# A GRU by sweeps with a mixture of experts: 16-bit gate tensors, and another order of loads and start-up work

**Profile.** The page is one execution under the profiler, slowest core; times in us unless marked ns, Lnnn a source line. Parts: engine busy times, 40 slices in busy tenths (PEclk is TensorE's granted clock), DMA queues, the critical chain, the costliest instruction groups (busy, mean ns, idle before and its releaser), DMA issues.

```text
span 71.3 us, 1887 instructions; the slowest of 8 cores (70.7 to 71.3 us)
## 1 busy us (share of the span) xinstructions
PE 66.1 (93%) x566; PEld 56.3 (79%) x566; DVE 56.9 (80%) x238; ACT 52.7 (74%) x221; POOL 9.5 (13%) x20
## 2 busy tenths in 40 slices
PE   5978799999999989999999999999999999999960
PEld 5964477787876756899999999999978888668950
DVE  0024989999999999999999999999992699987630
ACT  0718599999999999999999999999833595260000
POOL 6319600100000000000000000000007970000000
DMA  0570384000000000000000000000000000000031
GB/s 0 124 258 7 69 339 171 0 9 0 0 0 9 0 0 0 0 0 0 5 9 0 0 5 0 0 0 0 9 0 0 5 0 0 0 0 0 9 108 39
DMA packets 1342, 2.10 MB, mean 29 GB/s; under 512 B 284, under 2 KB 1204, under 8 KB 1332
## 3 DMA queue, kind: packets, MB, share of 16 engines
q1 hardware_dynamic: 1044, 1.74, 7.6%
q10 hardware_dynamic: 288, 0.24, 1.1%
HBM read 1.71 MB, written 0.26 MB: 28 GB/s over the span
## 4 chain that ended last, share of the span: by engine, by line
PE 59%; DVE 19%; issue 7%; DMA 6%; ACT 5%; DVEq 0%
PE bank L324 36%; PE bank L492 10%; DVE state_round L770 7%; DVE reset_round L762 6%; DMA w_in_sb<-w_in 6%; DVE update L766 6%; PE bank L554 5%; PE bank L547 3%; PE bank L531 1%; PE bank L503 1%; ACT cand L646 1%; ACT z_gate L643 1%; ACT r_round L640 1%; PE bank L385 1%; ACT cand L634 1%
## 5 line engine op out<-in xcount | busy, mean ns | idle before, releaser
L766 DVE SCALAR_TENSOR_TENSOR update<-z_gate,cand 128x128 f32<-128x128 f32 x60 | 16.6, 279 | 1.5 <-ACT cand L634 0.8
L646 ACT ACTIVATE cand<-bank 128x128 f32<-128x128 f32 x56 | 15.8, 282 | 1.1 <-PE bank L324 0.8
L324 PE MATMUL bank<-state_full,w_rec_sb 128*128 128x128 f32 x96 | 16.0, 289 | 0.0
L643 ACT ACTIVATE z_gate<-bank 128x128 f32<-128x128 f32 x56 | 15.9, 285 | 0.0
L770 DVE TENSOR_TENSOR_SCAN state_round<-z_gate,update 128x129 f16<-128x129 f32 x32 | 13.5, 426 | 0.0
L324 PE MATMUL bank<-state_round,w_rec_round 128*128 128x128 f16 x60 | 12.5, 221 | 0.8 <-DVE state_round L770 0.2
L324 PEld LDWEIGHTS bank<-state_full,w_rec_sb 128*128 128x128 f32 x96 | 12.5, 190 | 0.4
L324 PE MATMUL bank<-x_round,w_in_round 128*128 128x256 f16 x44 | 11.3, 274 | 0.7 <-ACT w_in_round L626 0.7
L324 PE MATMUL bank<-ones_round,bias_diagonal 128*128 128x256 f16 x44 | 11.5, 273 | 0.3 <-POOL bias_diagonal L996 0.3
L324 PE MATMUL bank<-reset_full,w_rec_sb 128*128 128x128 f32 x56 | 11.3, 283 | 0.2
L770 DVE TENSOR_TENSOR_SCAN state_full<-z_gate,update 128x129 f32<-128x129 f32 x24 | 10.1, 420 | 0.0
(11 more groups left out here) (100 smaller groups left out, 104.3 us busy)
## 6 DMA issues: line engine op xcount, KB each, us to landing
moe_w<-w_moe SPq DMA_DIRECT2D x1, 968.0 KB
x_sb<-x_t SPq DMA_DIRECT2D x2, 128.0 KB, 4.2
w_in_sb<-w_in ACTq DMA_DIRECT2D x1, 195.0 KB, 4.3
w_rec_sb<-w_rec SPq DMA_DIRECT2D x1, 192.0 KB, 4.3
out_t<-out_sb SPq DMA_DIRECT2D x1, 128.0 KB, 1.8
out_t<-out_sb SPq DMA_DIRECT2D x2, 64.0 KB, 1.7
small_sb<-small ACTq DMA_DIRECT2D x1, 34.5 KB, 4.5
sel_sb<-selectors SPq DMA_DIRECT2D x1, 24.0 KB
```

Source lines behind the costliest of these rows:

```text
L324: return pe.matmul(dst, lhs, rhs, start=start, stop=stop, skip_group_check=True)
L643: return act.activation(z_gate[:, b:b + count, 1:SLOT], by_row(bank_of(Z, b, count)), ACT.Sigmoid)
L646: return act.activation(row_tokens(cand, b, count), bank_of(H, b, count), ACT.Tanh)
L766: return dve.scalar_tensor_tensor(out=update[:, b:b + count, 1:SLOT], in0=z_gate[:, b:b + count, 1:SLOT], scalar=1.0, in1=by_row(row_token ...
```

**Timings so far.**

| | before |
|---|---|
| time, median of 3 runs | 73.04 us (72.91 to 75.81) |
| profiled execution | 73.15 us, span of the slowest core 71.3 us |
| granted clock, all cores | 1.000 |
| PE busy | 66.1 us (93%) |
| DVE busy | 56.9 us (80%) |
| ACT busy | 52.7 us (74%) |
| POOL busy | 9.5 us (13%) |
| chain that ended last | PE 59%, DVE 19%, issue 7%, DMA 6%, ACT 5% |

**Reference program.**

```python
def step(H, xs):
    xz, xr, xh = xs
    Z = jax.nn.sigmoid(xz + H @ Whz.T + bhz)
    R = jax.nn.sigmoid(xr + H @ Whr.T + bhr)
    H_tilda = jnp.tanh(xh + R * H @ Whh.T + bhh)
    H_new = Z * H + (1.0 - Z) * H_tilda
    Y = H_new @ Whq.T + bhq
    return (H_new, Y)
...
s = sigmoid(x_flat @ router_w.T + t_bias); top 2 of s + router_bias; gates = s_sel / sum
out = (silu(x @ sw1.T) * (x @ sw3.T) @ sw2.T + sum_e combine_e * gelu(x @ rw1_e) @ rw2_e) / 3
x = x + out
```

**Change tried.**

- Z gate, candidate and weighed candidate of the first and the 16-bit sweeps go to 16-bit tensors (z_round, cand_round, update_round; the data of the first and the last begin at element 2), which weighing and scan then read.
- Loads: the R columns of the input weights are a transfer of their own on the SP queue; the rest of them, now with the condition (initial state), comes first on ACT's queue and the second half of x behind it; the small constants come after the recurrent weights.
- The bias diagonals are made by VectorE before its first weighing, no longer by GpSimd.
- Both exact candidate inputs and their high parts are computed before the item loop; subtractions, low parts and exact gates are spread over other items.
- Waits that another wait implies are left out (the Z wait before the weighing, one of two before the reset product, cand_low from the second full sweep on).
- Before the experts, the router matmul of sequence 0 comes ahead of the warming matmuls, of which there are 6 instead of 10.

```diff
-EXACT_CAND = {4: 0, 6: 1}
-KEEP_HIGH = {6: 0, 8: 1}
-SUBTRACT_HIGH = {8: 0, 9: 1}
-KEEP_LOW = {9: 0, 11: 1}
-EXACT_GATE = dict(zip((10, 11, 12, 14, 18, 20, 22, 26), GATE_PIECES))
-KEEP_GATE = dict(zip((17, 19, 21, 25, 29, 31, 32, 33), GATE_PIECES))
+SUBTRACT_HIGH = {4: 0, 6: 1}
+KEEP_LOW = {8: 0, 9: 1}
+EXACT_GATE = dict(zip((10, 11, 12, 14, 18, 22, 26, 28), GATE_PIECES))
+KEEP_GATE = dict(zip((17, 21, 25, 27, 29, 31, 32, 33), GATE_PIECES))
-WARM_UP, WARM_WAIT, WARM_TURN = 72, 6, 10
+WARM_UP, WARM_WAIT, WARM_TURN = 72, 6, 6
...
+        z_round = sb("z_round", [P, B, ROUND_SLOT], F16)
+        cand_round = sb("cand_round", [P, N], F16)
+        update_round = sb("update_round", [P, B, ROUND_SLOT], F16)
...
+        def z_of(item):
+            return z_gate if is_full(item) else z_round[:, :, 1:1 + SLOT]
+        def cand_of(item):
+            return cand if is_full(item) else cand_round
+        def update_of(item):
+            return update if is_full(item) else update_round[:, :, 1:1 + SLOT]
...
# sync
-            sp.dma_start(tokens(x_sb, 1), tokens(x_t, 1)).then_inc(x_loaded[1], 16)
+            sp.dma_start(w_in_sb[:, 0:Z * P], w_in[:, 0:Z * P]).then_inc(w_in_r_loaded, 16)
             sp.dma_start(w_rec_sb[:, :], w_rec).then_inc(w_rec_loaded, 16)
             sp.wait_ge(w_rec_loaded, 16)
+            sp.dma_start(small_sb[:, :], small).then_inc(small_loaded, 16)
...
# tensor
             pe.wait_ge(w_in_h_rounded, 1)
             add_input(H, 0).then_inc(first_done, 1)
-            pe.wait_ge(w_in_r_rounded, 1)
-            add_input(R, 0)
             keep_warm(banks[6], WARM_WAIT)
             pe.wait_ge(x_rounded, 2)
             add_input(Z, 1).then_inc(first_done, 1)
             add_input(H, 1).then_inc(first_done, 1)
+            pe.wait_ge(w_in_r_rounded, 1)
+            add_input(R, 0)
             add_input(R, 1)
...
             add_bias(R, 1)
+            for c in range(CHUNKS):
+                exact_cand_input(c)
             pe.wait_ge(diagonal_ready, H + 1)
             first_biases(0)
...
-                if item in EXACT_CAND:
-                    exact_cand_input(EXACT_CAND[item])
...
+                    router(turn, 0, (0,))
                     keep_warm(banks[2], WARM_TURN)
-                router(turn, 0)
+                router(turn, 0, range(1 - turn, CB))
...
# scalar
-            act.dma_start(w_in_sb[:, :], w_in).then_inc(w_in_loaded, 16)
-            act.dma_start(small_sb[:, :], small).then_inc(small_loaded, 16)
+            act.dma_start(w_in_sb[:, Z * P:], w_in[:, Z * P:]).then_inc(w_in_loaded, 16)
+            act.dma_start(tokens(x_sb, 1), tokens(x_t, 1)).then_inc(x_loaded[1], 16)
...
+            for c in range(CHUNKS):
+                keep_high(c)
             for item in range(B, ITEMS + 2):
...
-                    if item in KEEP_HIGH:
-                        keep_high(KEEP_HIGH[item])
...
# vector
+            for gate in range(GATES):
+                dve.tensor_scalar(bias_diagonal[:, gate * P:(gate + 1) * P], ident_bf[:, :], bias_sum[:, gate:gate + 1], None, ALU.mult).then_inc(diagonal_ready, 1)
...
-            def weigh_cand(b, count=1):
-                return dve.scalar_tensor_tensor(out=update[:, b:b + count, 1:SLOT], in0=z_gate[:, b:b + count, 1:SLOT], scalar=1.0,
-                                                in1=by_row(row_tokens(cand, b, count)), op0=ALU.subtract, op1=ALU.mult)
-            def scan_states(b, out):
-                return dve.tensor_tensor_scan(out[:, b, 0:SLOT], z_gate[:, b, :], update[:, b, :], 0.0, ALU.mult, ALU.subtract)
+            def weigh_cand(b, z, data, out, count=1):
+                return dve.scalar_tensor_tensor(out=out[:, b:b + count, 1:SLOT], in0=z[:, b:b + count, 1:SLOT], scalar=1.0,
+                                                in1=by_row(row_tokens(data, b, count)), op0=ALU.subtract, op1=ALU.mult)
+            def scan_states(b, z, data, out):
+                return dve.tensor_tensor_scan(out[:, b, 0:SLOT], z[:, b, 0:SLOT], data[:, b, 0:SLOT], 0.0, ALU.mult, ALU.subtract)
...
             def weigh_of(item):
-                dve.wait_ge(z_done, item + 1)
                 dve.wait_ge(cand_done, item + 1)
-                weigh_cand(item % B).then_inc(update_done, 1)
+                weigh_cand(item % B, z_of(item), cand_of(item), update_of(item)).then_inc(update_done, 1)
             def reset_of_item(item):
-                dve.wait_ge(r_done, r_swept(item))
-                dve.wait_ge(state_done, item - B + 1)
+                if keeps_reset(item):
+                    dve.wait_ge(state_done, item - B + 1)
+                else:
+                    dve.wait_ge(r_done, r_swept(item))
```

More of the change, by code:

```diff
@@ L73 @@
 W_END = W_ROUTER_T + E
-S_COND = 0
-S_BHQ = S_COND + B
+S_BHQ = 0
 S_RBIAS = S_BHQ + 1
@@ L84 @@
 W_BIAS_REC = W_BIAS_IN + GATES
-W_IN_END = W_BIAS_REC + GATES
+W_COND = W_BIAS_REC + GATES
+W_IN_END = W_COND + B
 def gru_moe_program(nc: bass.Bass, x_t, w_in, w_rec, w_moe, small, selectors, out_t):
@@ L182, in gru_moe_program @@
         all_rows = [banks[gate * CHUNKS] for gate in range(GATES)]
-        small_loaded, w_in_loaded, w_rec_loaded, moe_loaded = sem("small_loaded"), sem("w_in_loaded"), sem("w_rec_loaded"), sem("moe_loaded")
+        small_loaded, w_in_loaded, w_in_r_loaded, w_rec_loaded, moe_loaded = sem("small_loaded"), sem("w_in_loaded"), sem("w_in_r_loaded"), sem("w_rec_loaded"), sem("moe_loaded")
         x_loaded = [sem(f"x_loaded{c}") for c in range(CHUNKS)]
@@ L412, in seed_cand @@
                 if full:
-                    pe.wait_ge(cand_low, chunk_of(item) + 1)
+                    if item < FULL_ITEM:
+                        pe.wait_ge(cand_low, chunk_of(item) + 1)
                     seed_exact_cand(chunk_of(item))
@@ L497, in read_out, with router @@
                 add(by_row(out_ps[c]), weights(W_Q), rows(state_end, c, 1, SLOT), stop=True).then_inc(y_done, CB)
-            def router(turn, c):
-                for n in range(CB):
+            def router(turn, c, only=range(CB)):
+                for n in only:
                     b = c * CB + n
@@ L504, in router @@
                                    skip_group_check=True)
-                mm.then_inc(scores_done, 1)
+                if CB - 1 in only:
+                    mm.then_inc(scores_done, 1)
             def shared_hidden(turn, c, n):
@@ L629, in first_z @@
                 act.wait_ge(first_done, in_order(Z, c))
-                act.activation(z_gate[:, b:b + count, 1:SLOT], by_row(bank_of(Z, b, count)), ACT.Sigmoid, bias=bias_of(Z)).then_inc(z_done, count)
+                act.activation(z_of(b)[:, b:b + count, 1:SLOT], by_row(bank_of(Z, b, count)), ACT.Sigmoid, bias=bias_of(Z)).then_inc(z_done, count)
             def first_cand(c, b, count):
                 act.wait_ge(first_done, in_order(H, c))
-                act.activation(row_tokens(cand, b, count), bank_of(H, b, count), ACT.Tanh, bias=bias_of(H)).then_inc(cand_done, count)
+                act.activation(row_tokens(cand_of(b), b, count), bank_of(H, b, count), ACT.Tanh, bias=bias_of(H)).then_inc(cand_done, count)
             def bank_of(gate, b, count):
@@ L640, in r_gate, with z_gates, candidates @@
                 return act.activation(row_tokens(out, b, count), bank_of(R, b, count), ACT.Sigmoid)
[L642 to L646, removed]
+            def z_gates(b, out, count=1):
+                return act.activation(out[:, b:b + count, 1:SLOT], by_row(bank_of(Z, b, count)), ACT.Sigmoid)
+            def candidates(b, out, count=1):
+                return act.activation(row_tokens(out, b, count), bank_of(H, b, count), ACT.Tanh)
             def refill(gate, item):
@@ L683, in _ @@
                     act.wait_ge(h_pre, swept(item - 2))
-                    candidates((item - 2) % B).then_inc(cand_done, 1)
+                    candidates((item - 2) % B, cand_of(item - 2)).then_inc(cand_done, 1)
                     refill(Z, item - 2)
@@ L696, in _ @@
                     act.wait_ge(z_pre, swept(item))
-                    z_gates(item % B).then_inc(z_done, 1)
+                    z_gates(item % B, z_of(item)).then_inc(z_done, 1)
             def scores(turn, c):
@@ L745, in _ @@
             dve.memset(z_gate[:, :, 0:1], 0.0)
+            dve.memset(z_round[:, :, 1:2], 0.0)
             def round_x(c):
@@ L752, in _ @@
             dve.wait_ge(w_in_loaded, 16)
-            dve.tensor_tensor(bias_sum[:, :], w_in_sb[:, W_BIAS_IN:W_BIAS_REC], w_in_sb[:, W_BIAS_REC:W_IN_END],
+            dve.tensor_tensor(bias_sum[:, :], w_in_sb[:, W_BIAS_IN:W_BIAS_REC], w_in_sb[:, W_BIAS_REC:W_COND],
                               ALU.add).then_inc(bias_ready, 1)
+            cond = w_in_sb[:, W_COND:W_IN_END].rearrange("p (b t) -> p b t", t=1)
+            dve.tensor_scalar(update_round[:, :, 1:2], cond, -1.0, None, ALU.mult)
             round_x(1)
-            dve.wait_ge(small_loaded, 16)
-            cond = small_sb[:, S_COND:S_COND + B].rearrange("p (b t) -> p b t", t=1)
```

(37 more changed lines are left out.)

**Outcome.** New time over old: 1.0131, so slower.

The time rises from 73.16 us to 74.08 us (medians of 10 runs each; 73.48 to 74.33 after). The ratio of the runs is 1.0131, 95% interval 1.0092 to 1.0170: slower by 1.3%. The forecast was 72.2 us, range 70.8 to 72.9.

The account below looks back on a forecast made before the run. VectorE bounds the 16-bit sweeps to about 27.4 us, TensorE is full from 28 us. Sure gains of at most 0.75 us take 73.04 to about 72.3, a faster weighing to about 71.1; predicted 72.2 us, range 70.8 to 72.9.

Parts of the forecast that it names:

- The first exact work ahead of the items: Before the first item: exact candidate matmuls and high-part copies leave the item loop; 0.5 us won of 1.23 us.
- Left-out waits: VectorE: dropping implied waits saves nothing visible, since its starts are as close with two waits as with one.
- Transfers in pieces: Start-up loads: input weights in two transfers may land 0.15 us sooner.
- Four warming matmuls: At the end of the kernel: four fewer warming matmuls give 0.1 us.
- the open term: 16-bit sweeps: weighing 0.07 us faster an item with 16-bit operands, 1.2 us let through, about 71.1 us; chance 0.4.
- The bad case: Before the items: high-part copies precede the first reset gate, diagonals delay the first weighing; 0.8 us lost, 73.6 us.
- The sum: The sure gains together: 0.75 us at most, 73.04 to about 72.3 us.

**Why the prediction was wrong.**

**The main cause, which it did not have at all.** It summed the path up to the last computation and put the end, from there to the landed stores, at no change without a reason. The computing did end 0.56 us sooner (mean of 8 cores, 68.49 to 67.93 us), but the stores behind it took 1.27 us longer (tail of 2.44 to 3.71 us). The change made TensorE's instruction stream 20 instructions shorter, and with that the last 16384-byte fetch of its instructions fell on the stores: 0.1 to 0.3 us ahead of the last matmul on most cores instead of 1.85 us. One of the 16 shares of the first store then ended 1.6 to 2.3 us behind the other 15: its packets started within 0.02 us of the end of the fetch on all 8 cores. The third store's issue on the same queue took up to 1.3 us instead of 0.33. With 20 waits added to TensorE's stream, all of them already met or implied, the changed kernel took 72.52 us, 0.55% less than before; with the same 20 instructions taken from the kernel before, and nothing else, that one took 73.81 us, 1.4% more. With the small load moved off the queue that stores it stayed at 73.89 us, so the number of transfers on that queue is not the cause. The fetch explains a tail of 3.25 us, which the kernel before had with the 20 instructions gone. The 0.46 us from there to 3.71 us are put down to a second, later fetch (8192 bytes, behind VectorE's branch), which only the changed kernel has. That part is argued, and no run isolates it.

The Trainium skill, Runtime: NRT & Kernel Launch, Instruction fetch mechanics, says that instructions come in blocks of 16 KiB (256 instructions), that a sequencer drives its own DMA queue for them, and that a taken branch to a block which is not loaded forces a fetch. TensorE's 16384-byte packets agree; the later packets of the other instruction queue are 8192 bytes, as is the one behind VectorE's branch. By the trace, TensorE's fetch started 1.1 to 1.2 us behind its branch over the fallback on 7 of 8 cores of the changed kernel, and 0.5 us ahead of it on 7 of 8 cores of the kernel before. That the first is a fetch for the branch's target and the second one for the next block in order fits both; it is argued and not shown.

**The first exact work ahead of the items: 0.5 us expected, nothing won.** Moving the exact candidate matmuls and high-part copies shortened the gap between the 5th and the 6th scan (core 1: 1.08 us before, 0.68 us after). But the two copies, 0.91 us on the chain, stood in front of the first reset gate, and the first to the fifth scan took 0.25 us longer (0.13 to 0.25 us in the five kernels with this order: 2.68 to 2.80 us against 2.55). With the waits put back that the change had left out on VectorE, the 28 items behind took only 0.15 us less than before (19.85 against 20.00). The net is between nothing and a loss of 0.1 us.

**Left-out waits: nothing expected, 0.57 us won.** The prediction read the distance of starts on one item and took all 28 to be like it, with no gap, 0.66 us each. That item is not late, and a second wait hides behind the operation in front. Before the change 11 or 12 of the 28 items took 0.80 us in the mean, and all of them 20.00 us, not 28 x 0.66 = 18.5 us. Where the weighing waits for the candidate, the second wait adds 0.07 us. With the waits ahead of VectorE's weighing and reset product put back, the 16-bit sweeps took 19.85 us, without them 19.29 us; that is 0.57 of the 0.71 us by which they got shorter.

**Transfers in pieces: 0.15 us expected, not shown.** The first scan started at 6.83 and 6.82 us in the mean, with cores from 6.45 to 7.33 us before and 6.56 to 7.91 us after. The 7.91 us is the one core where x landed late. Over the profiled executions of all kernels with the new loads it started at 6.44 to 6.82 us (mean 6.63, five kernels), with the old ones at 6.70 and 6.83 us. A gain of the expected size may be there, and the scatter of the landings covers it.

**Four warming matmuls: 0.1 us expected, 0.06 us at most.** The last scan to the last output operation took 15.52 us before, 15.51 us after, and 15.46 us in the kernel before with only these four and 12 waits of TensorE gone.

**16-bit operands: the open term.** It was right not to count on them, and the chance of 0.4 for a faster weighing was not needed: 279 ns with both types, 0.42 us for the scan with both. With TensorE's 20 instructions put back in both, the kernel took 72.47 us with the three tensors in 32 bits and 72.52 us with them in 16. The Trainium skill, VectorE: DVE Perf Modes, What auto-detection actually checks, takes two elements a cycle for tensors that are all 16-bit, capped by what firmware enables for the operation. The reset product follows it (218 against 289 ns), the weighing and the scan do not get the faster rate here.

**The bad case.** The prediction's way to a slower time (both copies ahead of the first reset gate) did happen, at 0.25 us instead of 0.8, and would not have made the kernel slower.

**What was luck.** The sum has 0.75 us up to the last computation, and the computing ended 0.56 us sooner. With the fetch off the stores the kernel took 72.52 us, which lies in the forecast's range of 70.8 to 72.9. Both are near by luck: the largest term, 0.5 us, gave nothing, and a term put at nothing gave 0.57 us.

**What to carry to other kernels.**

Look at the stores behind the last computation as a stage of its own: compare issue duration and time to landing between the two traces, and where one share of 16 signals late, look for an instruction fetch in the DMA view at that moment. When a kernel with a long unrolled stream and a branch at its end is changed by a few instructions, its end can move by 1 us for no reason that the edit shows; a handful of satisfied waits in a stretch where that engine idles shows whether that is so, and may be worth keeping. Leave out waits that are implied where the operation behind them is late, and time a new operand type by one row before rewriting tensors for it.

**What the runs showed of the hardware.**

- An instruction fetch is a packet of 16384 bytes for TensorE that took 0.9 to 1.4 us (median 1.0) with no store under way, in the kernel before, and 1.2 to 1.5 us beside a store on 7 of 8 cores of the changed kernel. The store's share of eight packets started when the fetch ended (68.76 us on core 1, where the other 15 shares had started all of theirs by 67.67 us), and six of its packets took 109 to 138 ns instead of 46 ns. It ended 1.9 us late (70.03 against 68.10 us). Why the packets behind a fetch are slower was not tried.
- A store behind a delayed one is held up in its issue: 876 to 1296 ns instead of 333 for the third one, on 7 of 8 cores of the changed kernel. On core 0, where the fetch began after the third issue, no issue was long and the stores still landed late (2.3 to 4.0 us).
- A second wait ahead of a VectorE operation is free where the operation in front still runs, and costs 0.07 us where the engine is waiting for it (the weighing starts 0.10 instead of 0.03 us behind the end of the candidate).
